# Pair transfers first in SyncE's chunk, products P and A ahead of the layer-0 product on VectorE

## The diff under test

On SyncE, the copy of a later chunk's rows and, at k = 0, the eight transfers of the next slab's pairs come at the head of the chunk. On VectorE, P and A of a chunk come ahead of the layer-0 product of the next chunk. On ScalarE the three copies into `pairB` are spread over k = 2, k = 3 and k = 0 of the next slab, each behind `copy_x`.

```diff
@@ SyncE, step
+                if c + 7 < NC:
+                    sp.wait_ge(s_rows, 16 * (c + 7 - BUFS) + 16)
+                    if c + 8 < NC:
+                        copy_rows(c + 8, 0, s_rows)
+                if k == 0 and (i + 1 < NS):
+                    sp.wait_ge(s_p16, i + 1)
+                    load_pairs(i + 1)
                 if 1 <= c < NC - 1:
                     spread_hb(c + 1, (k + 1) % BUFS)
                 if c + 3 < NC:
                     sp.wait_ge(s_xps, c + 3)
                     load_x4(c + 3)
                 if c + 7 < NC:
-                    sp.wait_ge(s_rows, 16 * (c + 7 - BUFS) + 16)
-                    if c + 8 < NC:
-                        copy_rows(c + 8, 0, s_rows)
                     sp.wait_ge(s_rep, 16 * c + 48)
                     repeat_rows(c + 7)
...
                 if c + 2 < NC:
                     sp.wait_ge(s_p1["R"], c + 1)
                     load_hi(c + 2, k)
-                if k == 0 and (i + 1 < NS):
-                    sp.wait_ge(s_p16, i + 1)
-                    load_pairs(i + 1)
@@ ScalarE, step
                 cast_dp("C", c)
-                if k == 2 and pairs:
-                    second16(i + 1, 0)
                 if c + 2 < NC:
                     copy_x(c + 2)
+                if k == 0:
+                    second16(i, 2)
+                elif k >= 2 and pairs:
+                    second16(i + 1, k - 2)
                 cast("Q", c)
                 if c + 1 < NC:
                     copy_ha(c + 1, (k + 1) % BUFS)
                 if k == 1 and pairs:
                     round16(i + 1)
-                if k == 2 and pairs:
-                    second16(i + 1, 1)
                 cast("S", c)
-                if k == 2 and pairs:
-                    second16(i + 1, 2)
@@ VectorE, step
-                if 2 <= c < NC - 1:
-                    layer0(c + 1, (k + 1) % BUFS, i + (k + 1) // BUFS)
                 dve.wait_ge(s_ha, c + 1)
                 dve.wait_ge(s_xhi[k % 2], 64 * (BUFS // 2 * i + k // 2 + 1))
                 mult("P", c, k)
                 mult_dp("A", c, k)
-                if c < 2:
-                    layer0(c + 1, c + 1, 0)
+                if c + 1 < NC:
+                    layer0(c + 1, (k + 1) % BUFS, i + (k + 1) // BUFS)
```

## The program it belongs to

```python
h = x
for i, (W, b) in enumerate(zip(Ws, bs)):          # W0: 128 x 32*32, W1: 128 x 64*32, W2: 1 x 64*32
    z = jnp.einsum('bhd,bmd,ohm->bod', h, x, W.reshape(O, H, F))
    z = jax.nn.relu(z + b[None, :, None])
    if i < n_layers - 1:
        h, direct = z[:, :half, :], z[:, half:, :]
    else:
        direct = z
    directs.append(direct)
return jnp.sum(jnp.concatenate(directs, axis=1), axis=-1)
```

## Where the time went without the edit

| what | before |
|---|---|
| time, median of 3 runs | 2174.18 us |
| time of the profiled execution / its span | 2178.8 us / 2177.0 us |
| mean granted clock of TensorE | 0.962 |
| PE (TensorE matmul) busy | 2003.8 us, 92% |
| DVE (VectorE) busy | 1862.0 us, 86% |
| POOL (GpSimd) busy | 1847.2 us, 85% |
| ACT (ScalarE) busy | 1613.2 us, 74% |
| mean busy share of the DMA engines, from 1000 to 1068 us, per quarter | 0.66, 0.69, 0.83, 0.96 |

### One profiled run, no edit

The page is one execution under the profiler, slowest core; times in us unless marked ns, Lnnn a source line. Parts: engine busy times, 40 slices in busy tenths (PEclk is TensorE's granted clock), DMA queues, the critical chain, the costliest instruction groups (busy, mean ns, idle before and its releaser), DMA issues.

```text
span 2177.0 us, 23773 instructions
## 1 busy us (share of the span) xinstructions
PE 2003.8 (92%) x7512; PEld 1415.5 (65%) x7512; DVE 1862.0 (86%) x1340; ACT 1613.2 (74%) x1811; POOL 1847.2 (85%) x584
## 2 busy tenths in 40 slices
PE   6899999999999999998999999999999999999997
PEld 2566676666676666766666666667666667666665
DVE  6788988888888889888899888898888898888986
ACT  4677777777877777777777777787777787777875
POOL 0888889888898888898888988889988889888896
PEclk9999999999999999999999999999999999999999
DMA  8877877778777878777787777877777977788871
GB/s 191 188 181 176 200 162 175 168 181 195 178 168 174 180 173 195 163 169 173 176 200 169 174 173 173 192 179 181 173 180 170 205 171 164 172 175 189 184 160 54
DMA packets 287870, 381.31 MB, mean 175 GB/s; under 512 B 109504, under 2 KB 109504, under 8 KB 287488
## 3 DMA queue, kind: packets, MB, share of 16 engines
q1 hardware_dynamic: 286832, 378.20, 77.1%
q10 hardware_dynamic: 912, 1.59, 0.2%
HBM read 345.53 MB, written 17.84 MB: 167 GB/s over the span
## 4 chain that ended last, share of the span: by engine, by line
PE 58%; SPq 16%; POOL 15%; DMA 5%; issue 3%; ACT 2%; DVE 1%; ACTq 0%; POOLq 0%; DVEq 0%
PE z L441 43%; PE z L414 14%; POOL prodl L347 13%; SPq L233 6%; DMA xb<-x_chunks 4%; SPq L213 3%; SPq L221 3%; SPq L226 2%; POOL prod L337 2%; SPq L206 1%; ACT direct L526 1%; PE z L422 1%; SPq L209 1%; POOL pairA L342 1%; PE uz L458 0%
## 5 line engine op out<-in xcount | busy, mean ns | idle before, releaser
L347 POOL TENSOR_TENSOR prodl<-prod,prodh 128x2048 fp32r<-128x2048 f32 x508 | 1763.2, 3508 | 45.0 <-ACT prodh L515 42.3
L441 PE MATMUL z<-prodh,w1Th 128*128 128x512 f32 x2032 | 831.4, 409 | 143.5 <-POOL prodl L347 140.5
L515 ACT CAST prodh<-prod 128x2048 fp32r<-128x2048 f32 x508 | 753.0, 1483 | 265.1 <-PE z L441 156.2
L441 PE MATMUL z<-prodl,w1Th 128*128 128x512 f32 x2032 | 814.7, 401 | 0.0
L441 PE MATMUL z<-prodh,w1Tl 128*128 128x512 f32 x2032 | 812.2, 400 | 0.0
L441 PEld LDWEIGHTS z<-prodh,w1Th 128*128 128x128 f32 x2032 | 396.1, 195 | 311.7 <-POOL prodl L347 170.8
L414 PE MATMUL z<-prod,w0T 128*128 128x512 f32 x1024 | 460.1, 592 | 1.5 <-DVE prod L690 1.5
L441 PEld LDWEIGHTS z<-prodh,w1Tl 128*128 128x128 f32 x2032 | 395.2, 194 | 87.4
L441 PEld LDWEIGHTS z<-prodl,w1Th 128*128 128x128 f32 x2032 | 396.6, 195 | 80.6
L716 DVE TENSOR_TENSOR prodl<-dp,prodh 128x1024 fp32r<-128x1024 f32 x254 | 309.6, 1219 | 135.3 <-ACT prodh L520 135.3
L414 PEld LDWEIGHTS z<-prod,w0T 128*128 128x128 f32 x1024 | 193.6, 189 | 196.7 <-issue 185.0
(11 more groups left out here) (75 smaller groups left out, 815.6 us busy)
## 6 DMA issues: line engine op xcount, KB each, us to landing
xlo<-x_chunks SPq DMA_DIRECT2D x512, 256.0 KB, 6.8
xhi<-x_chunks SPq DMA_DIRECT2D x512, 256.0 KB, 4.6
x<-x_chunks SPq DMA_DIRECT2D x512, 64.0 KB, 2.0
hbs<-direct SPq DMA_DIRECT2D x252, 64.0 KB, 2.8
hbs<-direct SPq DMA_DIRECT2D x126, 128.0 KB, 2.8
x_chunks<-in_r_x_dram SPq DMA_DIRECT2D x132, 64.0 KB, 2.4
xa<-x_chunks SPq DMA_DIRECT2D x128, 64.0 KB, 4.0
xb<-x_chunks SPq DMA_DIRECT2D x128, 64.0 KB, 3.6
```

Source lines behind the costliest of these rows:

```text
L347: nc.gpsimd.tensor_tensor(prodl[:, tiles(n), :], prod1[:, tiles(n), :], prodh[:, tiles(n), :].bitcast(F32), ALU.subtract).then_inc(s_lo[n], 1)
L441: mm = nc.tensor.matmul(z1[:, :], w, p, start=first and t == FIRST[n] and m == 0, stop=last and t == FIRST[n] + COUNT[n] - 1 and m == len( ...
L515: nc.scalar.copy(prodh[:, tiles(n), :], prod1[:, tiles(n), :]).then_inc(s_hi[n], 1)
```

## A guess before measuring

The prediction took the loop through VectorE and ScalarE as the bound: 4 x 15.4 + 1.8 = 63.4 us per four chunks against 66.8, 31 times 3.4 us is 105 us, 2174 - 105 = 2069 us; predicted 2070 us, range 2000 to 2120.

## Measured

Faster: a run takes 3.1% less time than it did.

| what | before | after |
|---|---|---|
| time, median | 2174.7 us (4 runs, 2167.41 to 2180.2) | 2106.3 us (4 runs, 2104.95 to 2107.96) |
| span of the profiled execution | 2177.0 us | 2106.2 us |
| mean granted clock of TensorE | 0.962 | 0.994 |
| PE busy | 2003.8 us, 92% | 1967.4 us, 93% |
| DVE busy | 1862.0 us, 86% | 1850.7 us, 88% |

The ratio after to before is 0.9688, 95% interval 0.9658 to 0.9717: 3.1% faster.

The account below looks back on a forecast made before the run.

Parts of the forecast that it names:

- The pair wait goes: GpSimd's 265.3 us of waiting for `xb` (32 waits, 8.3 us each) nearly all goes when SyncE issues the pair transfers first.
- TensorE alone would set the end near 1990 us: With the transfer wait gone, TensorE alone would set the kernel's end, near 1990 us, but for the longer loop.
- The new order closes a loop of 15.4 us a chunk: VectorE and ScalarE: layer 0 ahead of R delays `ha` and the next P; 7.7, 3.4 and 4.3 us, 15.4 a chunk.
- A pairB copy adds 0.6 us to three chunks of four: ScalarE, in the loop: three of four chunks hold a pairB copy, an estimated 0.6 us each, 1.8 us per four chunks.
- Four chunks took 66.8 us before, and 3.4 us less for each of 31 slabs: Whole kernel: four chunks fall from 66.8 to 63.4 us; 31 times 3.4 us saves 105 us.
- The feared case: TensorE waiting about a microsecond every chunk keeps its granted clock low: about 2210 us; any slower result had chance 0.04.

## Afterwards

### Why the prediction was right or wrong

The main cause of the outcome: two halves of the change work against each other. Issuing the pair transfers at the head of SyncE's chunk removes the wait that held the kernel, and alone it takes the time from 2175.3 to 1981.2 us, TensorE's own pace. Putting P and A, two of the layer-1 products, ahead of the layer-0 product on VectorE gives 131 us of it back, because the next product, R, comes later, and ScalarE's whole step waits behind R: VectorE and ScalarE then wait for each other in a loop of 15.4 to 16.2 us a chunk, where TensorE has 14.6 us of work (15.8 us in the chunk with layer 2). The full change took 2106.3 us, and with VectorE's old order put back in it, 1975.5 us. What is left is the 3.1% that was measured. (A slab is four chunks, k = 0 to 3; z0 and z1 are TensorE's results of layers 0 and 1; `ha` is the operand of P; the pairB copies are three small copies on ScalarE, one each at k = 2, 3 and 0 after the change.)

Step by step:

- The pair wait goes. Right. GpSimd waited 265.3 us in 32 waits for `xb` before and 48.1 us in 2 after, both at the start. In one slab after the change the transfers are issued at 1007.4 to 1012.5 us where GpSimd's product that needs them starts at 1020.15 us, with no wait.
- TensorE alone would set the end near 1990 us. Right: 1981.2 us with SyncE's part alone.
- The new order closes a loop of 15.4 us a chunk, from P over A, layer 0 and R to ScalarE's cast of R, z1, z0, C, x, Q, `ha` and the next P. Right: with the pairB copies moved behind `ha`, three chunks of four took 15.4 to 15.5 us. After the change itself the chunk without a copy took 15.41 us, but TensorE's work ended there within 0.1 us of the loop, so that figure alone would not show it. The Trainium skill, PSUM — Partial Sum Buffer, section Engine vs sequencer instructions, says that the queues of ScalarE, VectorE and GpSimd are strictly first in, first out. The traces agree: after the change ScalarE idles 2.71 us for R, until 1056.07 us, in front of the reading of z1, which needs nothing of this R and whose last matmul had ended at 1054.4 us. One late operand at the head of a queue delays all behind it.
- A pairB copy adds 0.6 us to three chunks of four. Too small a figure: those chunks took 16.23, 16.21 and 16.10 us, 0.7 to 0.8 us more than 15.41. Without a copy ScalarE starts the cast of Q 0.52 us after the x copy (1029.17 to 1029.69), 0.08 us before that copy ends; with one, each of the three starts only when the last has ended, and Q starts 1.27 us after x (1060.76 to 1062.03). The added time is 0.75 us, not the copy's own 0.62 us. A slab is 63.95 us, where 63.4 us were summed.
- Four chunks took 66.8 us before, and 3.4 us less for each of 31 slabs. The slab of before was read from one place; the mean of 30 slabs is 66.6 us, and that of after 64.2 us (the first of them took 68.2 us, and every fourth 64.5 to 64.6 us). The true saving is 2.4 us for each of 30 slabs, 71 us and not 105. Of the 34 us between them, the loop's size, nearly all of it pairB's, is 17 us (0.55 x 30), the mean of before 6 us, the mean of after against its typical slab 8 us, and the count of slabs 3 us. So 2106 us came and not 2070 us; the range held it.
- The feared case, a granted clock that stays low because TensorE waits in every chunk, did not come. TensorE waited 0.7 to 1.4 us in three of four chunks at a granted clock of 1.00, and 0.994 over the kernel. Before, it waited 5.47 us in one piece, and in the 16 us from 1002 us on the granted clock was 0.82: at first 1.2 GHz (matmuls of 0.63 us), then 2.4 GHz (0.39 us). The Trainium skill, TensorE: Matmul & The Clock Gate, section What's actually happening, says that the throttled state is the default and activity releases it. The trace agrees: TensorE worked on without a pause from 1002 us, and its matmuls fell from 0.63 us (until 1007.3 us) to 0.39 us. The clock is part of the gain: the 42 matmuls behind that wait took 12.60 us before, and the same 42 take 9.74 us at full clock after the change (from 1014.25 us on).

What the pairB copies cost in the loop was tested as well. Moved behind the copy of `ha`, they left the loop, and the kernel took 2061.6 us, 45 us less. The three chunks that lost a copy became 0.7 us shorter each, 15.4 to 15.5 us. The fourth became 0.7 us longer, 16.1 us, since TensorE's own work with layer 2 holds it, so the gain was 1.5 us a slab and not 2.3.

VectorE's order alone, with the transfers where they were, made the kernel slower: 2236.6 us against 2175.3. The chunk that the pair wait makes late is no longer than before (20.5 us against 20.9 us), but the other three take 48.0 us together against 45.8 us; two of them run at the loop's pace, 15.4 and 15.5 us. So the two costs add up, to 68.4 us a slab.

What stays open: whether some other order of ScalarE's work would let the new VectorE order pay. It wasn't tried. ScalarE's part of the change was timed only with VectorE's old order, where it is worth 5.7 us (1981.2 against 1975.5 us). In the new loop it may cost time: the kernel before had one of the three pairB copies ahead of `ha`, and this part puts all three there. No run had the other two parts without it.

### What to carry to other kernels

When a change moves work on an engine with an in-order queue, add up the whole loop until the same instruction comes round again, over all engines, and compare it with the busiest engine's work per turn. Here VectorE had 14.3 us of work a chunk and TensorE 14.6 (15.8 in one of four), and moving 2.2 us of layer 0 from the time in which VectorE waits for `ha` to a place between `ha` and R made a 15.4 us loop that neither engine's busy time shows. And a change of several parts should be timed part by part: this one was worth 3.1% as a whole, and 9.2% with one of its three parts left out.

### What the runs showed of the hardware

A copy of 0.62 us on 32 partitions, put between a copy and a cast of 128 partitions on ScalarE (after the change), cost 0.75 us of start-to-start time (1.27 us against 0.52 us). Waits of TensorE of 1.2 us on average in 88 of 128 chunks (after the change, 103.9 us in all) left the granted clock at 1.00 in the stretch shown and at 0.994 over the kernel, while single waits of 3.3 us (VectorE's order alone, 0.89 over the 16 us from 1026 us on) and 5.5 us (before, 0.82 over the 16 us from 1002 us on) were followed by a lower one.
